# Rebuilding the first graph attention of an eight-stage kernel: order of the adjacency loads, preparation of the values, and the neighbour sums

## Chip, cores and metric

The kernel runs on one core of one Trainium2 chip. The metric is the device time of one execution in microseconds (us), as the median of several runs.

## What is computed

Tokens x (2048 x 128) with a residual pass four graph attentions and four feed-forward blocks, in turn (g0, f0, g1, f1, g2, f2, g3, f3); each works on the layer-normalized tokens. The change is in g0, with four heads of 32 features over a 2048 x 2048 adjacency matrix:

```
x_prime = einsum('nd,hdf->hnf', input, weights) + biases[:, None, :]
S = leaky_relu(s_src[:, :, None] + s_dst[:, None, :], 0.2)
S_masked = where(adj + eye > 0, S, -1e9)
attention = softmax(S_masked, axis=-1)
h = einsum('hij,hjf->hif', attention, x_prime)
```

s_src and s_dst are products of x_prime with two vectors per head. f0 is a small network with one of 16 experts for each of 64 groups of 32 tokens; the other blocks are attentions of one head and mixtures of experts.

## The kernel before

Engines run side by side, ordered by semaphores that the kernel sets and waits on by hand: SyncE (SP) issues loads, TensorE (PE) multiplies, ScalarE (ACT) and VectorE (DVE) work on tiles, GpSimd (POOL) does small sums and indirect DMAs. `at("g0.m1", n)` is the n-th count of a stage's semaphore.

g0 avoids an exponential per pair. exp(leaky_relu(a_i + b_j)) is exp(a_i) exp(b_j) where the sum is positive and exp(0.2 a_i) exp(0.2 b_j) elsewhere. So values weighted by exp(b_j) and by exp(0.2 b_j) are prepared once (`VF`), split into three bf16 parts (`VH`: PARTS = 3), and the sums over neighbours become products of 0/1 masks with them:

- Front: normalization (L1204 to L1213, the reciprocal root on GpSimd, L507), transposes (L655), score products with 8 columns (L668), value products (L675), 16 broadcasts of a row of scores (L686) which ScalarE writes to `ABC` (L1021). A small table for f0 (`routes`, L1234 to L1252) is made on VectorE from TensorE's products L672, L673 and L689; L689 is queued behind the broadcasts.
- Adjacency: 16 row tiles of 1 MB (`in_adjt`) come through two buffers; `masks(upto)` on VectorE makes each a bf16 mask (L1223), with two small operations for the diagonal (L1226, L1227). SyncE's load j waits until mask j - 2 is made.
- Values: VectorE multiplies (L1303), casts to bf16 (L1312) and subtracts (L1318), in two passes over all 16 tiles.
- Neighbour sums over the whole mask, L701: 256 bf16 products of 128x128 by 396 columns, in two rounds of eight row tiles, each tile in a PSUM bank of its own. ScalarE empties the banks (L1052), GpSimd adds the three parts (L531, L532).
- Eight units (4 heads x 2 halves of 1024 rows): for each of 16 tiles j, VectorE makes the mask of positive sums (`M1`, four buffers), 10 of 16 from a ScalarE result (L1037, then L1341), six by itself (L1343); TensorE multiplies it (L718, 8 products of 198 columns) into four banks, which ScalarE empties (L1062); GpSimd combines the sums (`head_out`, L549 to L555) and VectorE takes the reciprocal (L1331). `head_out` is followed by VectorE's reciprocal of the unit before: it stands behind the masks of the next unit.

Beside this, SyncE writes 32 blocks of 2 MB (`blank`) over a DRAM table that f2 needs, and loads f0's expert weights, the first of them when given counts of M1 are reached. In f2, GpSimd scatters 96 tiles of results (L607); VectorE reuses a tile's buffer after the scatter of its pair of tiles.

## Time and profile before

| | us |
|---|---|
| median of 3 runs | 1109.6 |
| the runs | 1101.36, 1109.6, 1109.84 |
| the profiled execution | 1099.21 |
| its span | 1097.5 |
| TensorE / VectorE / ScalarE / GpSimd busy | 818.9 / 616.9 / 404.3 / 272.9 |

The profile is one execution. Its span is the time from the first to the last instruction; 1.7 us lie around it. Times in rows count from the start of the span. PE is TensorE, PEld its weight loads, DVE VectorE, ACT ScalarE, POOL GpSimd, SP SyncE; PEclk is the granted clock of TensorE as a share of 2.4 GHz.

### The profile page before, as it was taken

What the parts mean: (1) busy time and instruction counts of PE and PEld (TensorE: products, weight loads), DVE (VectorE), ACT (ScalarE), POOL (GpSimd) and SP (SyncE); (2) the same over time, 40 slices, a digit from 0 to 9 for tenths busy, and PEclk for the clock granted to TensorE, in tenths of its full rate; (3) what the DMA queues carried; (4) which work ended last, traced back from release to release, by engine and by line L of the source; (5) the groups of instructions that cost most, each with busy time, mean ns of one, the idle gap of its engine ahead of it and who ended that gap; (6) DMA issues with size and microseconds to landing.
All of it is one profiled execution on the core that took longest, in us unless ns stands there. A gap on an engine that the chain in (4) does not pass through costs nothing.

```text
span 1097.5 us, 16120 instructions
## 1 busy us (share of the span) xinstructions
PE 818.9 (75%) x4961; PEld 606.3 (55%) x4965; DVE 616.9 (56%) x1751; ACT 404.3 (37%) x733; POOL 272.9 (25%) x385
## 2 busy tenths in 40 slices
PE   4709885777279967947999955955998717995697
PEld 3404475766259943426677752545996614444475
DVE  4577177888658746644233344655654364654565
...
DMA packets 88703, 138.66 MB, mean 126 GB/s; under 512 B 11986, under 2 KB 35648, under 8 KB 86593
## 3 DMA queue, kind: packets, MB, share of 16 engines
...
## 4 chain that ended last, share of the span: by engine, by line
PE 59%; DVE 16%; POOL 9%; issue 5%; DMA 3%; ACT 3%; SPq 3%; POOLq 0%; DVEq 0%; ACTq 0%
PE ps L791 10%; PE ps L965 8%; PE ps L974 8%; PE ps L739 5%; PE ps L701 4%; POOL arena L549 4%; PE ps L807 3%; PE ps L910 3%; PE ps L655 3%; PE ps L918 3%; DVE arena L1341 2%; DVE arena L1343 2%; DVE ln_stats L1204 2%; POOL ln_rstd L507 2%; PE ps L781 1%
## 5 line engine op out<-in xcount | busy, mean ns | idle before, releaser
L718 PE MATMUL ps<-arena 128*128 (+1 forms) x1024 | 109.2, 271 | 43.0 <-DVE arena L1343 30.1
L1678 DVE SCALAR_TENSOR_TENSOR x_residual<-ps,arena,x_residual 128x128 f32<-128x128 f32 x256 | 72.0, 344 | 103.7 <-PE ps L974 103.7
L718 PEld LDWEIGHTS ps<-arena 128*128 128x128 bf16 x1024 | 97.6, 107 | 54.8 <-issue 24.8
L791 PE MATMUL ps<-arena 128*128 128x512 f32 x256 | 113.4, 606 | 12.1 <-DVE arena L1452 12.1
L974 PEld LDWEIGHTS ps<-arena 128*128 128x128 f32 x768 | 96.4, 193 | 30.3 <-issue 29.6
L1037 ACT ACTIVATE arena<-arena 128x1024 bf16<-128x1024 f32 x80 | 88.1, 1148 | 67.7 <-DVE arena L1341 41.1
L1137 ACT ACTIVATE arena<-ps,arena 128x512 f32<-128x512 f32 x96 | 66.1, 688 | 111.2 <-PE ps L965 110.5
L607 POOL DMA_INDIRECT y_by_token<-arena,x_normed x96 | 94.4, 983 | 38.0 <-issue 19.6
L965 PE MATMUL ps<-x_normed_t,arena 128*128 128x512 f32 x192 | 96.3, 614 | 1.6 <-DVE x_residual L1663 1.6
L974 PE MATMUL ps<-arena 128*128 128x128 f32 x768 | 96.7, 276 | 0.0
L1452 DVE SCALAR_TENSOR_TENSOR arena<-arena,small,mask_t 128x2048 f32<-128x2048 f32 x32 | 75.1, 2351 | 34.5 <-PE ps L791 34.5
L791 PEld LDWEIGHTS ps<-arena 128*128 128x128 f32 x256 | 49.7, 195 | 75.8 <-issue 75.8
L1170 ACT ACTIVATE arena<-ps,arena 128x128 f32<-128x128 f32 x192 | 60.1, 364 | 69.8 <-PE ps L910 66.9
L655 PE MATMUL ps<-identity,x_normed 128*128 128x128 f32 x112 | 29.8, 460 | 72.5 <-DVE x_normed L1213 72.5
L1341 DVE TENSOR_TENSOR arena<-mask_t,arena 128x1024 bf16<-128x1024 bf16 x80 | 65.7, 851 | 29.7 <-ACT arena L1037 25.9
L1110 ACT ACTIVATE arena<-arena,small,scores_u 128x2048 f32<-128x2048 f32 x32 | 66.8, 2093 | 37.9 <-DVE arena L1452 37.9
L701 PE MATMUL ps<-arena,mask_t 128*128 128x396 bf16 x256 | 48.0, 347 | 35.6 <-DVE arena L1312 35.5
L507 POOL TENSOR_TENSOR ln_rstd<-ln_var_eps,minus_half 128x16 f32<-128x16 f32 x7 | 20.5, 2934 | 211.3 <-DVE ln_var_eps L1210 211.3
L1343 DVE SCALAR_TENSOR_TENSOR arena<-arena,scores_ab,mask_t 128x1024 bf16<-128x1024 f32 x48 | 67.3, 1402 | 0.7 <-PE ps L718 0.7
L655 PEld LDWEIGHTS ps<-identity,x_normed 128*128 128x128 f32 x112 | 20.4, 182 | 80.9 <-DVE x_normed L1213 43.3
L910 PE MATMUL ps<-arena 128*128 128x128 f32 x384 | 61.9, 285 | 0.2 <-DVE arena L1593 0.2
L918 PE MATMUL ps<-arena 128*128 128x128 f32 x384 | 59.5, 278 | 0.2 <-ACT arena L1170 0.2
...
## 6 DMA issues: line engine op xcount, KB each, us to landing
x_by_expert<-blank_rows SPq DMA_DIRECT2D x32, 2064.0 KB, 23.5
...
arena<-in_adjt SPq DMA_DIRECT2D x16, 1024.0 KB, 4.9
...
```

The lines of the kernel that those rows point to most:

```text
L607: nc.gpsimd.indirect_dma_start(out=y_tok, out_offset=bass.IndirectOffsetOnAxis(ap=YIDX[:, n:n + 1].bitcast(U32), axis=0), in_=YS[:, b, :], ...
L655: nc.tensor.transpose(PS[:, t // TPC, (t % TPC) * P:(t % TPC + 1) * P], XN[:, t, :], IDENT[:]).then_inc(S(f"{ph}.xnt_ps"), 1)
L701: last = mm(PS[:, i, 0:396].rearrange("p (h s w) -> p h s w", h=HEADS, s=PARTS), MASK[:, j, t * P:(t + 1) * P], VH[:, j, :, :, FH + 1:], s ...
L718: last = mm(PS[:, 4 * ib + i // 2, (i % 2) * 198:(i % 2 + 1) * 198], M1[:, n % M1R if isinstance(n, int) else (ib * T + j) % M1R, i * P:(i ...
L791: last = mm(PS[:, c, :], XV[:, j, :], QT[:, j % 2, c * CH:(c + 1) * CH], start=(j == 0), stop=(j == T - 1))
L910: last = mm(PS[:, 2 + b % 2, k * P:(k + 1) * P], WSLOT[b][:, k * P:(k + 1) * P], XGT[:, b % 2, :], start=True, stop=True)
L918: last = mm(PS[:, 4 + b % 2, 0:D], HTS[:, b % 2, k, :], WSLOT[b][:, W2AT + k * D:W2AT + (k + 1) * D], start=(k == 0), stop=(k == KH - 1))
L965: mm(PS[:, 2 * (s % 2) + k, :], M["w1"][:, b, k * P:(k + 1) * P], XNT[:, c * CH:(c + 1) * CH], start=True, stop=True).then_inc(S(f"{ph}.h_ ...
L974: last = mm(PS[:, 4 + s % 2, t * P:(t + 1) * P], M["ht"][:, s % 2, k, t * P:(t + 1) * P], M["w2"][:, b, k, :], start=(k == 0), stop=(k == ...
L1037: A(REACH[:, f % 4, :], ABC[:, h, ib * HB:(ib + 1) * HB], ACT.Relu, bias=NB[:, j, h:h + 1], scale=-BIG).then_inc(S("g0.reach"), 1)
L1341: V.tensor_tensor(M1[:, n % M1R, :], MASK[:, j, ib * HB:(ib + 1) * HB], REACH[:, at_far % 4, :], ALU.is_gt).then_inc(S("g0.m1"), 1)
L1343: V.scalar_tensor_tensor(M1[:, n % M1R, :], ABC[:, h, ib * HB:(ib + 1) * HB], AB[:, j, 4 + h:5 + h], MASK[:, j, ib * HB:(ib + 1) * HB], AL ...
```

## The change

- Order of loads: the adjacency tiles are issued by SyncE right behind x; the weights of g0 and f0's routes are issued by ScalarE. `ADJ_OF` gives each tile one of four buffers: two lie in the still unused last quarter of `MASK`, one in the arena, one in `XN`, which is free after the transposes.
- Front: the score weights stand as 8 more columns beside the value weights, so a product has 136 columns and the score products go; the broadcasts use four banks that are free earlier; the table for f0 is made ahead of them.
- Values: four groups of four tiles. VectorE multiplies (`weigh`), ScalarE casts the high part, VectorE subtracts for the middle one (`middle`), GpSimd takes the high part off (`rest`), VectorE subtracts for the low one (`low`). Masks are made between the groups. ScalarE's other broadcasts stand between its casts.
- Neighbour sums: round one as before (eight row tiles); of round two, four row tiles are multiplied in turn with unit 0 and four with unit 1. ScalarE empties the banks of a unit and of these sums ahead of the next unit. Units go through the heads of the first half, then of the second.
- Blank writes: 14, 4, 3, 3 ahead of f0 and 8 behind, instead of 12, 5, 5, 4 and 6 (and one small one), gated by units 5, 6, 7 instead of 2, 4, 6. In f2, a buffer is reused after all eight scatters of its half of the ring.

```
+VG = 4
+ADJ_OF = [0, 1, 2, 0, 1, 3, 2, 0, 1, 3, 2, 0, 3, 2, 3, 2]
...
-        REACH = region(4 * HB // 2, at=vf_at + M1R * HB // 2).bitcast(BF16).rearrange("p (r n) -> p r n", r=4)
-        NB = region(T * HEADS, at=vf_at + M1R * HB // 2 + 2 * HB).rearrange("p (t h) -> p t h", t=T)
+        M1 = region(M1R * HB // 2).bitcast(BF16).rearrange("p (r n) -> p r n", r=M1R)
+        NB = region(T * HEADS).rearrange("p (t h) -> p t h", t=T)
+        REACH = XN[:].rearrange("p t d -> p (t d)").bitcast(BF16).rearrange("p (r n) -> p r n", r=4)
...
+        late = MASK[:, 12:16, :].rearrange("p t n -> p (t n)").bitcast(I32)
+        ADJ = [late[:, 0:N], late[:, N:2 * N], region(N).bitcast(I32), XN[:].rearrange("p t d -> p (t d)").bitcast(I32)]
...
+            for j in range(T):
+                before = [k for k in range(j) if ADJ_OF[k] == ADJ_OF[j]]
+                if before:
+                    sp.wait_ge(*at("mask", before[-1] + 1))
+                elif ADJ_OF[j] == 3:
+                    sp.wait_ge(*at("g0.xnt_ps", T))
+                load(ADJ[ADJ_OF[j]], dram["adjt"][j * P:(j + 1) * P, :], f"adj{ADJ_OF[j]}")
             attention_weights(1)
             load(b3row[:], dram["g3_b"].partition_broadcast(P), "w_g3")
...
+                sp.wait_ge(*at("g0.m1", (HEADS + h + 1) * T))
                 experts0(first, last)
-                blank((17, 22, 26)[h])
+                blank((18, 21, 24)[h])
             sp.wait_ge(*at("x_done", 1))
...
-                nc.gpsimd.tensor_tensor(dst, dst, src[:, :, 2, :], ALU.add).then_inc(S("g0.rm"), 1)
+            for v in range(T // VG):
+                pool.wait_ge(*at("g0.mid", v + 1))
+                own = VF[:, v * VG:(v + 1) * VG]
+                nc.gpsimd.tensor_tensor(own, own, VH[:, v * VG:(v + 1) * VG, :, 0, :], ALU.subtract).then_inc(S("g0.rest"), 1)
...
-                    head_out(h, ib)
+            mask_sums(0, TH)
+            mask_sums(TH, TH + 4)
+            head_out(0, 0)
+            mask_sums(TH + 4, T)
+            for n in range(1, 2 * HEADS):
+                head_out(n % HEADS, n // HEADS)
...
             pe.wait_ge(*at("g0.xnt", NC))
-            pe.wait_ge(*at("g0.wa", 2))
-            for t in range(T):
-                last = mm(PS[:, 6, t * 8:(t + 1) * 8], XNT[:, t * P:(t + 1) * P], WA[:], start=True, stop=True)
-            last.then_inc(S("g0.ab_ps"), 1)
...
-                last = mm(PS[:, t // TPC, (t % TPC) * P:(t % TPC + 1) * P], XNT[:, t * P:(t + 1) * P], w0cat[:], start=True, stop=True)
-                if t % TPC == TPC - 1:
+                last = mm(PS[:, t // 3, (t % 3) * 136:(t % 3 + 1) * 136], XNT[:, t * P:(t + 1) * P], w0cat[:], start=True, stop=True)
+                if t % 3 == 2 or t == T - 1:
                     last.then_inc(S("g0.hx_ps"), 1)
...
+            pe.wait_ge(*at("f0.slots", 1))
+            mm(PS[0:1, 7, P:P + SLOTS], RG[0:GROUPS, :], ROHS[0:GROUPS, :], start=True, stop=True).then_inc(S("f0.table_ps"), 1)
...
-                        pe.wait_ge(*at("g0.hx", n + 1))
-                    else:
+                    if n == 1:
+                        pe.wait_ge(*at("f0.tables", 2))
+                    elif n in (2, 3):
+                        pe.wait_ge(*at("g0.hx", 6))
+                    elif n >= 4:
                         pe.wait_ge(*at("g0.abc", n - 3))
-                    mm(PS[:, n % 4, :], WA1B[:, h, :], XNT[:, c * CH:(c + 1) * CH], start=True, stop=True).then_inc(S("g0.abc_ps"), 1)
-
-            pe.wait_ge(*at("f0.slots", 1))
...
+            for j in range(T):
+                pe.wait_ge(*at("mask0", j + 1))
+                pe.wait_ge(*at("g0.vh", j // VG + 1))
+                for i in range(TH):
+                    mask_sum(j, i, i)
+
+            def head_sum(n, h, j, half):
+                pe.wait_ge(*at("g0.m1", n * T + j + 1))
+                for i in range(TH):
+                    last = mm(PS[:, 4 * half + i // 2, (i % 2) * 198:(i % 2 + 1) * 198], M1[:, j % M1R, i * P:(i + 1) * P],
+                              VH[:, j, h, :, :] if isinstance(h, int) else VH[:, j, bass.ds(h, 1), :, :],
+                              start=(j == 0 and i % 2 == 0), stop=(j == T - 1), skip_group_check=True)
+                last.then_inc(S("g0.m1_used"), 1)
+
+            pe.wait_ge(*at("g0.mask_copied", 4))
+            for j in range(T):
+                head_sum(0, 0, j, 0)
+                if j == 0:
+                    pe.wait_ge(*at("g0.mask_copied", TH))
+                for i in range(4):
+                    mask_sum(j, TH + i, 4 + i)
+            pe.wait_ge(*at("g0.mask_copied", TH + 4))
+            for j in range(T):
+                head_sum(1, 1, j, 1)
+                if j == 0:
+                    pe.wait_ge(*at("g0.copied", 1))
+                for i in range(4):
+                    mask_sum(j, TH + 4 + i, i)
+            pe.wait_ge(*at("g0.mask_copied", T))
+            for j in range(T):
+                head_sum(2, 2, j, 0)
+            pe.wait_ge(*at("g0.copied", 2))
+            for j in range(T):
+                head_sum(3, 3, j, 1)
+            with pe.Fori(0, HEADS // 2) as q:
+                for half in range(2):
+                    n = q * 2 + HEADS + half
+                    pe.wait_ge(*at("g0.copied", n - 1))
                     for j in range(T):
-                        n = (2 * h + ib) * T + j
...
+
+            load(w0t[:], dram["w0t"], "w_g0")
+            load(phi0[:], dram["phi0"], "w_g0")
+            load(bias0t[:], dram["bias0t"], "w_g0")
+            load(RIDI[0:GROUPS, :], dram["f0_route"].rearrange("(g a) -> g a", a=1), "w_routes")
+            load(w0cat[:, 0:D], dram["w0cat"], "w_g0")
...
             A(AU[:, :, 4:8], AU[:, :, 4:8], ACT.Exp, scale=-REST).then_inc(S("g0.uv"), 1)
+            act.wait_ge(*at("f0.tables", 2))
+            for v in range(T // VG):
+                act.wait_ge(*at("g0.vf", v + 1))
+                nc.scalar.copy(VH[:, v * VG:(v + 1) * VG, :, 0, :], VF[:, v * VG:(v + 1) * VG]).then_inc(S("g0.high"), 1)
+                abc(3 * v + 4, 3 * v + 7)
...
+            reach(4)
+            mask_sums(0, TH, 0, 0)
+            reach(len(BY_SCALAR) + 6)
+            act.wait_ge(*at("g0.rm", TH))
+            head_sums(0)
+            mask_sums(TH, TH + 4, 4, 4)
+            reach(2 * len(BY_SCALAR) + 6)
+            act.wait_ge(*at("g0.rm", TH + 4))
+            head_sums(1)
+            act.wait_ge(*at("g0.weighed", 1))
+            mask_sums(TH + 4, T, 0, 0)
             act.wait_ge(*at("g0.rm", T))
-            reach(len(BY_SCALAR))
-            for n in range(2 * HEADS):
-                ib = n % 2
+            for n in range(2, 2 * HEADS):
                 if n + 1 < 2 * HEADS:
                     reach((n + 2) * len(BY_SCALAR))
-                act.wait_ge(*at("g0.m1_used", (n + 1) * T))
...
+                if ph == "g0":
+                    masks(2)
...
             masks(3)
             routes()
+            masks(4)
...
+            for c in range(6):
+                n = min(3, T - 3 * c)
+                V.tensor_tensor(HX[:, 3 * c:3 * c + n, :], PS[:, c, 0:n * 136].rearrange("p (t c) -> p t c", t=n)[:, :, 0:D],
+                                bias0[:].rearrange("p (a d) -> p a d", a=1).to_broadcast([P, n, D]), ALU.add).then_inc(S("g0.hx"), 1)
+            table()
...
+            dve.wait_ge(*at("g0.hx", 6))
+            masks(6)
+            dve.wait_ge(*at("g0.uv", 2))
             hx4 = HX.rearrange("p t (h f) -> p t h f", h=HEADS)
...
+            def weigh(v):
+                own = slice(v * VG, (v + 1) * VG)
+                for br in range(2):
+                    vcol = AV[:, own, 4 * br:4 * br + 4].rearrange("p t (h a) -> p t h a", a=1)
+                    V.tensor_tensor(VF[:, own, :, br * (FH + 1):br * (FH + 1) + FH], hx4[:, own], vcol.to_broadcast([P, VG, HEADS, FH]), ALU.mult)
+                    last = V.tensor_copy(VF[:, own, :, br * (FH + 1) + FH], AV[:, own, 4 * br:4 * br + 4])
+                last.then_inc(S("g0.vf"), 1)
+
+            def middle(v):
+                own = slice(v * VG, (v + 1) * VG)
+                dve.wait_ge(*at("g0.vf", v + 1))
+                dve.wait_ge(*at("g0.high", v + 1))
+                V.tensor_tensor(VH[:, own, :, 1, :], VF[:, own], VH[:, own, :, 0, :], ALU.subtract).then_inc(S("g0.mid"), 1)
+
+            def low(v):
+                own = slice(v * VG, (v + 1) * VG)
+                dve.wait_ge(*at("g0.mid", v + 1))
+                dve.wait_ge(*at("g0.rest", v + 1))
+                V.tensor_tensor(VH[:, own, :, 2, :], VF[:, own], VH[:, own, :, 1, :], ALU.subtract).then_inc(S("g0.vh"), 1)
+
+            weigh(0)
+            weigh(1)
+            middle(0)
+            weigh(2)
+            masks(8)
+            middle(1)
+            low(0)
+            weigh(3)
+            middle(2)
+            low(1)
+            masks(10)
+            middle(3)
+            low(2)
+            masks(12)
+            low(3)
+            masks(T)
             dve.wait_ge(*at("g0.abc", HEADS * NC))
...
+            for half in range(2 * HEADS):
+                h, ib = half % HEADS, half // HEADS
...
+                                           MASK[:, j, ib * HB:(ib + 1) * HB], ALU.is_gt, ALU.mult).then_inc(S("g0.m1"), 1)
+                if half:
```

## Rows read from the trace of the kernel before

**Rows 1.** Busy table cut by stretch: busy us per engine, clock, DMA share, GB/s

```profile
50.00:84.00 34.00, 0.00 (x0) 0.00 (x0) 26.05 (x52) 0.69 (x4) 0.00 (x0) 0.55 0.75 276
168.00:206.50 38.50, 27.48 (x256) 24.80 (x256) 32.70 (x35) 25.09 (x28) 18.09 (x17) 0.87 0.95 298
```

**Rows 2.** Timeline, 0 to 62 us: start, duration, engine, line, idle before in brackets

```profile
9.48 51.17 SPq L352 DMA_DIRECT2D arena<-in_adjt  x9
...
10.73 3.17 DVE L1204 BATCH_NORM_STATS2 ln_stats<-x_residual 128x6 f32<-128x128 f32 x16
...
28.58 6.04 PE L675 MATMUL ps<-w_cat,x_normed_t 128*128 128x128 f32 x32
...
48.67 0.27 DVE L1251 SCALAR_TENSOR_TENSOR arena<-ps,arena 1x112 f32<-1x112 f32 x1 [8.13 <-PE ps L689]
```

**Rows 3.** Groups of instructions, shapes apart, 0 to 140 us: count, busy, mean ns, idle

```profile
L1223 DVE TENSOR_SCALAR mask_t<-arena 128x2048 bf16<-128x2048 int32 x16 | 19.6, 1223 | 13.0 <-DMA arena<-in_adjt 13.0
...
L1318 DVE TENSOR_TENSOR arena<-arena 128x2112 f32<-128x2112 f32 x4 | 9.4, 2354 | 0.1
```

**Rows 4.** Timeline, 62 to 150 us

```profile
84.09 48.13 PE L701 MATMUL ps<-arena,mask_t 128*128 128x396 bf16 x256 [35.45 <-DVE arena L1312]
...
108.71 0.10 PEld L701 LDWEIGHTS ps<-arena,mask_t 128*128 128x128 bf16 x1 [0.19 <-ACT arena L1052]
...
136.97 7.56 PE L718 MATMUL ps<-arena 128*128 128x198 bf16 x56 [4.75 <-ACT arena L1052]
...
144.54 6.34 ACT L1037 ACTIVATE arena<-arena 128x1024 bf16<-128x1024 f32 x6 [6.15 <-POOL arena L532]
```

**Rows 5.** Busy table cut by stretch, around round one and after the pause

```profile
84.00:90.00 6.00, 5.91 (x24) 2.89 (x25) 3.10 (x6) 0.00 (x0) 0.00 (x0) 0.68 0.61 205
90.00:96.00 6.00, 6.00 (x36) 3.25 (x34) 2.95 (x5) 0.00 (x0) 0.00 (x0) 1.00 0.94 323
137.00:144.00 7.00, 7.00 (x52) 6.52 (x53) 3.00 (x3) 1.39 (x4) 6.52 (x13) 0.61 1.06 366
```

**Rows 6.** SyncE's timeline, 0 to 345 us: DMA issues

```profile
87.15 72.26 SPq L352 DMA_DIRECT2D x_by_expert<-blank_rows  x13
168.28 0.38 SPq L352 DMA_DIRECT2D arena<-in_f_wr  x1
...
206.60 0.38 SPq L352 DMA_DIRECT2D arena<-in_f_wr  x1
```

**Rows 7.** DMA issues by line, 0 to 345 us: size and median us to landing

```profile
arena<-in_adjt SPq DMA_DIRECT2D x16, 1024.0 KB, 4.9
```

**Rows 8.** VectorE's timeline, 155 to 194 us

```profile
156.59 1.29 DVE L1341 TENSOR_TENSOR arena<-mask_t,arena 128x1024 bf16<-128x1024 bf16 x2
157.79 1.28 DVE L1343 SCALAR_TENSOR_TENSOR arena<-arena,scores_ab,mask_t 128x1024 bf16<-128x1024 f32 x1
...
164.39 2.15 DVE L1343 SCALAR_TENSOR_TENSOR arena<-arena,scores_ab,mask_t 128x1024 bf16<-128x1024 f32 x1
```

**Rows 9.** Who waited for whom, 137 to 290 us: us in total, times, longest

```profile
DVE rden L1331 <- POOLq L551: 20.3, 7, 2.9
```

**Rows 10.** Timeline, 262 to 345 us

```profile
261.69 3.28 POOL L549 TENSOR_TENSOR arena<-arena 128x528 f32<-128x528 f32 x2
...
276.22 2.21 PE L718 MATMUL ps<-arena 128*128 x24 [0.24 <-DVE arena L1343]
...
277.86 1.64 ACT L1062 COPY arena<-ps 128x396 f32<-128x396 f32 x4
...
281.76 1.78 DVE L1341 TENSOR_TENSOR arena<-mask_t,arena 128x1024 bf16<-128x1024 bf16 x1
...
296.76 3.18 DVE L1204 BATCH_NORM_STATS2 ln_stats<-x_residual 128x6 f32<-128x128 f32 x16
...
317.53 0.69 DVE L1377 TENSOR_TENSOR arena<-arena 128x514 f32<-128x514 f32 x1 [6.20 <-DMA arena<-in_f_wr]
```

**Rows 11.** Instructions on y_by_token: ns min/median/max, first and last start

```profile
L607 POOL DMA_INDIRECT y_by_token<-arena,x_normed x96: 982/983/994, 760.1 to 882.9; - x96
```

245 lines of the change are left out of this document (89 added, 156 removed).

## The prediction

> **What bounds the kernel now.** I read the busy table cut at the stage borders first, then the timeline of the first 300 us, then who waits for whom. The attention ahead of the first feed-forward block ends at 296.8 of 1097.5 us [rows 10]. TensorE does nothing from 50 to 84 us, VectorE works there 26.05 of 34 us, DMA is busy 0.75 [rows 1]. The timeline shows three parts. The front: normalization from 10.73, scores, value product (6.04 us), broadcasts; VectorE waits 8.13 us, to 48.67, for the small routing product that stands behind the broadcasts [rows 2]. Then adjacency: 16 loads through two buffers, the first issued at 9.48 [rows 2], 13.0 us of VectorE waits for them, and among them the split of the values into three bf16 parts, about 24 us of VectorE, 9.4 of them L1318 [rows 3]. TensorE starts the neighbour sums at 84.09, turns to round two at 108.7 and ends it at 132.2 [rows 4]. Third, eight units (head, half) of 16 masks. TensorE begins them at 136.97, ScalarE is held until 144.54 by GpSimd [rows 4]. From there a pair of units takes 38.3 us: SyncE's weight loads are released at 168.28 and 206.60 [rows 6]. In a pair VectorE is busy 32.70 of 38.5 us, TensorE 27.48 [rows 1]; the rest of VectorE is a wait of 2.90 us a unit ahead of the reciprocal, 20.3 us in seven [rows 9]. So a unit is bound by VectorE and GpSimd's chain behind it, with some 5.4 us of TensorE free.
>
> **The change, part by part.** Times are since the span's start.
>
> Start. Adjacency loads follow x at once, at about 2 to 3.5 us instead of 9.48; the weights of this stage and the route go to ScalarE's queue. No row shows a DMA issued from ScalarE. Bounds: if it issues and lands like SyncE's, the weights come as now, and the normalization starts at 10.7, or at 9; if up to 4 MB of x and adjacency at some 330 GB/s [rows 5] must pass first, at 14. I take 11, nearest to the present start, and keep +3 for the range. Two masks (1.65 us each: 1.22 [rows 3] and two small diagonal operations) move into the 3 us in which VectorE waits for the reciprocal root: +0.4. The score products (4.5 us of TensorE) go; their 8 columns ride in the value product, 6.04 us [rows 2] by 136/128. Values are ready at 31.2 instead of 34.6. Masks 2 and 3 (3.3 us) and the routing (3.7) lie beside that. Then scores, six additions of 0.55, the routing table and small operations, 6.2 us: VectorE is at 37.4, and the 8.13 us are gone, since the routing product now stands ahead of the broadcasts.
>
> Adjacency and values. VectorE has from 37.4 on 12 masks (19.8 us) and four groups. A group is two products of 512 columns (0.6 each, scaled from 2.35 us for 2112 [rows 3]), 0.3 of small copies, and two subtractions of 1056 columns (1.2 each): 3.9, four make 15.6 where now about 24 stand. ScalarE casts 1056 columns in 1.1 (six of its 1024-column operations take 6.34 [rows 4]). GpSimd subtracts: two of 528 columns take 3.28 [rows 10], so 3.3 for a group. Laid out in the written order: masks 4 and 5 to 40.8; three groups' first steps and masks 6 and 7 between them; the last group is weighed at 53.7. ScalarE's cast and last three broadcasts (0.7 each) follow it: 57.4. That chain, not the masks, lets TensorE start, as TensorE waits for all sixteen broadcasts.
>
> GpSimd beside VectorE. An operation of VectorE takes 2.15 beside it and 1.28 alone; without it a unit is 13.2 us (10 operations at a spacing of 0.60, 6 at 1.20) [rows 8], with some 9 us of GpSimd it is 16.3 (half of 32.70 [rows 1]): 0.34 us lost per us of GpSimd. Two of the four group subtractions lie ahead of 53.7, 6.6 us, so the bounds are 0 (never met) and 6.6 (VectorE stopped wholly). I take the unit's ratio, as its operations are of the same kind: +2, start at 59. The Trainium skill (SBUF — State Buffer, "Who interferes with whom") says that a VectorE instruction with two SBUF inputs and a GpSimd instruction that reads SBUF shut each other out for the whole instruction. By that the change's new GpSimd work could cost the full 6.6 and the start would be at 64; the single 2.15 agrees with it, the ratio of a whole unit is a third of it.
>
> The last loads need masks to free buffers: masks 12 to 15 go through two buffers, and a load lands 4.9 us after its issue [rows 7]. I get masks 14 and 15 at 74 and 76, with GpSimd's share 78. Round one is 128 products of 0.167 us (36 in 6.00 at clock 1.00), 21.3, and 1.9 for a first stretch at the lower level (0.68 granted in the first 6 us, of 1.2 and 2.4 GHz, after idling) [rows 5]: 59 to 82.4, just behind the last masks. Now it ends at 108.5: 26.1 earlier.
>
> Units. Round two (23.5 us alone now) is put half into unit 0, half into unit 1. TensorE then does 128 head products a unit (24 in 2.21, 0.092 each [rows 10]: 11.7) and 64 of 0.167 (10.7): 22.4 us, more than VectorE's 13 to 16, so these two are bound by TensorE. Ahead of units 1 and 2 TensorE waits until ScalarE has emptied eight banks: four take 1.64 [rows 10], four more likewise, less its own last 0.7: about 3.0 each. Unit 0 runs 83.3 to 105.7, unit 1 108.7 to 131.1, unit 2 from 134.1 with four masks ready, 12 at 1.13: 147.7. Unit 3: 16.3, to 164.0, with no wait at a reciprocal ahead of it, since GpSimd has ended unit 0 and 1 by then. Units 4 to 7 as now, 19.15 each: 240.6. From the end of round one that is 158.2 us. Now the last mask ends at 283.6 [rows 10], 175.1 after round one: 16.9 less, about half of it up to the end of unit 1 (now 168.3, then 134.1) and half in units 2 and 3. **Sum: 26.1 + 16.9 = 43 us.**
>
> Behind it. GpSimd's tail to 296.8 is unchanged. The feed-forward block waits 6.20 us for its weights, until 317.53 [rows 10]; GpSimd's gather is ready 0.7 later, so a load that is late costs in full after 2 to 3 us. The blank writes ahead of them on SyncE's queue are 24 instead of 26 and are gated at the ends of units 4, 5, 6 (183.3, 202.4, 221.6) instead of 1, 3, 5. At 5.6 us each (13 in 72.26 [rows 6]) with 2.3 to 3 us of expert weights a batch, 4, 3 and 3 of them end at 208, 228, 248; the weights are asked for at 254. Cost 0, covered by 6 us of empty queue and then the 2 to 3. The scatter's coarser count (8 writes instead of 2) lets VectorE run eight tiles ahead of GpSimd instead of fourteen; GpSimd sets that pace (983 ns a write, 96 of them [rows 11]) and I take 0, of 0 to 5. The rest of the program is untouched.
>
> The profiled execution took 1099.21 us: 1056. The three runs shown are 1101.4, 1109.6 and 1109.8; their median lies 10.4 above the profiled one, and from it the same sum gives 1067. I take **1062**, between.
>
> **Rivals.**
> 1. *The front gives back less.* Weights late behind adjacency (+3), GpSimd stopping VectorE wholly (+4.6 ahead of the start), the two-buffer end of the adjacency later (+4). Round one ends near 94, gain 31: 1068 to 1079. For it: 2.15 against 1.28; against it: VectorE still has idle places there. The Trainium skill (DMA: Bandwidth & Descriptors, "Queues, rings and completion order") says that a DMA engine takes turns between queues packet by packet; by it the small loads wouldn't stand behind 4 MB and the +3 falls away. No row here has two such queues at once.
> 2. *The gain turns into a wait for the feed-forward weights.* If blank writes take 7 us, the ten gated ones end at 262, 8 after the request: some 5 us lost, 1061 to 1072. For: SyncE's queue is nearly full up to there; against: 5.6 was measured on a full queue.
> 3. *Slower: TensorE's clock.* TensorE now works from 59 to 131 with hardly a rest. Were it granted the lower level throughout, round one would take 42.6 and units 0 and 1 44.8 each: +66 against 43, 1109.6 + 23 = 1133; it decides from two thirds of that stretch on. Against: full work was granted 1.00 in 90 to 96, and the low figures (0.68, 0.61) stand right behind pauses [rows 5].
> 4. *No effect.* TensorE, bound by order, does unit 0 and 1 no faster than round two and the units now, and masks stay bound by loads: within 1%. Against: the 13.0 us of load waits and the 8.13 fall by order alone.
> 5. *More.* Weights at 9 us, no stops by GpSimd, no half clock at the start: 50 and more, 1048 to 1059.
>
> **How the numbers follow.** Forecast (gain 36 to 48) 0.58; rival 1 0.18; rival 2 0.07; rival 3 0.03; rival 4 0.04; rival 5 0.10. The range 1046 to 1080 holds the forecast, rivals 1, 2 and 5, and the 10 us between profiled run and median. The forecast alone gives 1051 to 1074. A change of under 1% (11 us) can't be told from none here. Faster 0.93, same 0.04, slower 0.03.
>
> **What would show it.** Round one starts near 59 and ends near 82; in units 0 and 1 TensorE is over 90% busy and VectorE waits for it; two pauses of 3 us ahead of units 1 and 2; from unit 3 on 19.15 us and the 2.9 us waits as now; last mask near 241, the block's end near 254; the wait for feed-forward weights still near 6 us. Wrong would be: the broadcasts end well behind the last weighing, VectorE waits for adjacency more than 6 us after 40, a low clock in units 0 and 1, or a longer wait for the weights.

## Result and the profile after

The changed kernel takes **1069.23 us** (median of 4 runs, 1067.93 to 1073.73) against 1107.37 (1101.36 to 1109.84) for the kernel before: ratio 0.967, 95% interval 0.962 to 0.972, so 32 to 42 us less. The prediction was 1062 in 1046 to 1080. The profiled execution of after took 1073.73 us (span 1072.0), that of before 1099.21.

The first statistics of each block's normalization give a ruler through both programs:

| stage | before, us | after, us | moved |
|---|---|---|---|
| first normalization starts | 10.73 | 12.05 | +1.3 |
| first attention ends | 296.76 | 265.83 | -30.9 |
| first feed-forward block | 92.7 | 91.3 | -1.4 |
| second attention (untouched) | 97.1 | 101.1 | +4.0 |
| second feed-forward block (untouched) | 150.5 | 153.1 | +2.6 |
| all behind it (untouched) | 460.4 | 460.6 | +0.2 |

The changed stage gives back 30.9 us where the sum said 43. The two profiles differ by 25.5 us and the medians by 38.1. The gap between 30.9 and 25.5 lies in the two untouched stages behind, and it goes with the granted clock. The cut by stages shows it (columns: stretch, its length, busy us of TensorE, its weight loads, VectorE, ScalarE, GpSimd, granted clock, DMA share, GB/s). Before:

```profile
389.44:409.44 20.00, 11.58 (x54) 8.54 (x54) 10.21 (x62) 3.03 (x6) 3.28 (x2) 0.64 0.08 21
487.00:637.00 150.00, 133.72 (x737) 98.77 (x737) 52.05 (x237) 49.95 (x73) 2.96 (x1) 0.89 0.06 15
```

and after:

```profile
357.09:377.09 20.00, 11.58 (x51) 10.09 (x51) 8.85 (x53) 2.51 (x5) 2.90 (x1) 0.56 0.08 21
458.00:611.00 153.00, 136.25 (x736) 101.00 (x736) 52.52 (x236) 49.91 (x73) 3.10 (x2) 0.87 0.06 14
```

The program is the same there; 0.56 is granted instead of 0.64, and 0.87 instead of 0.89. In the fourteen profiles of this document, the second feed-forward block takes 150.4 to 150.5 us at 0.89 or 153.1 to 153.2 at 0.87, whatever the kernel. So the ruler of single stages below is trusted to some 2 us inside the first attention and to some 5 us over the whole program.

**Front and values.** Timeline of after, 0 to 62 us (start, duration, engine, line, operation; in brackets the idle time before and its releaser). It answers to [rows 2, 3].

```profile
3.37 0.45 ACTq L1033 DMA_DIRECT2D bias<-in_bias  x1
...
11.71 0.41 DVE L1312 COPY arena<-bias_t 32x512 f32<-32x512 f32 x1 [2.69 <-DMA bias<-in_bias]
26.08 3.97 PE L679 MATMUL ps<-w_cat,x_normed_t 128*128 128x136 f32 x32
...
36.57 1.22 DVE L1253 TENSOR_SCALAR mask_t<-mask_t 128x2048 bf16<-128x2048 int32 x1
...
44.94 2.57 POOL L526 TENSOR_TENSOR arena<-arena 128x1056 f32<-128x1056 f32 x1 [11.94 <-DVE arena L1360]
...
45.37 2.18 DVE L1353 COPY arena<-scores_v 128x16 f32<-128x16 f32 x1
...
48.07 0.17 DVE L1353 COPY arena<-scores_v 128x16 f32<-128x16 f32 x1
...
52.72 3.13 POOL L526 TENSOR_TENSOR arena<-arena 128x1056 f32<-128x1056 f32 x1 [5.20 <-DVE arena L1360]
53.73 2.67 DVE L1352 TENSOR_TENSOR arena<-arena,scores_v 128x512 f32<-128x512 f32 x1
...
56.40 0.68 DVE L1352 TENSOR_TENSOR arena<-arena,scores_v 128x512 f32<-128x512 f32 x1
...
58.40 3.14 POOL L526 TENSOR_TENSOR arena<-arena 128x1056 f32<-128x1056 f32 x1 [2.55 <-DVE arena L1360]
59.42 3.21 DVE L1253 TENSOR_SCALAR mask_t<-mask_t 128x2048 bf16<-128x2048 int32 x1
60.08 4.14 PE L700 MATMUL ps<-arena,mask_t 128*128 128x396 bf16 x12 [8.12 <-ACT arena L1052]
```

The bias row, the last of the five small loads that VectorE waits for, is issued at 3.37 and lands 8.3 us later; the normalization is queued behind that wait. Then the path runs as laid out: VectorE free at 36.57, round one from 60.08. Each of GpSimd's subtractions of 1056 columns stops one operation of VectorE: a copy of 16 columns takes 2.18 instead of 0.17, a product 2.67 instead of 0.68, a mask 3.21 instead of 1.22. The fourth, also a mask, is in the next lines. Two microseconds each, four times.

**Adjacency's end and round one's end.** Timeline of after, 62 to 120 us; it answers to [rows 4].

```profile
65.99 3.14 POOL L526 TENSOR_TENSOR arena<-arena 128x1056 f32<-128x1056 f32 x1 [4.45 <-DVE arena L1360]
...
67.00 3.22 DVE L1253 TENSOR_SCALAR mask_t<-arena 128x2048 bf16<-128x2048 int32 x1
...
79.41 1.23 DVE L1253 TENSOR_SCALAR mask_t<-x_normed 128x2048 bf16<-128x2048 int32 x1 [2.65 <-DMA x_normed<-in_adjt]
...
82.55 1.23 DVE L1253 TENSOR_SCALAR mask_t<-arena 128x2048 bf16<-128x2048 int32 x1 [1.42 <-DMA arena<-in_adjt]
...
84.03 0.23 DVE L1257 TENSOR_TENSOR mask_t<-mask_t,identity_bf 128x128 bf16<-128x128 bf16 x1
...
84.30 4.27 ACT L1074 ACTIVATE x_normed<-arena 128x1024 bf16<-128x1024 f32 x4 [24.27 <-DVE mask_t L1257]
84.32 1.58 PE L700 MATMUL ps<-arena,mask_t 128*128 128x396 bf16 x8 [0.23 <-DVE mask_t L1257]
...
88.47 3.20 ACT L1081 COPY arena<-ps 128x396 f32<-128x396 f32 x8
...
90.16 1.50 PE L714 MATMUL ps<-arena 128*128 128x198 bf16 x8 [4.25 <-ACT arena L1081]
...
117.01 1.50 PE L714 MATMUL ps<-arena 128*128 128x198 bf16 x8 [2.99 <-ACT arena L1081]
```

The last mask is there at 84.26, 6 us after the forecast. Two more things follow from it: ScalarE, told to start its additions only when all 16 masks are ready, does four of them (4.27 us) before it copies round one's sums, and TensorE stands 4.25 us ahead of unit 0.

**Units.** The busy table of after, cut at units 0, 1, 2 and at two later units; it answers to [rows 1, 5].

```profile
90.00:114.00 24.00, 23.78 (x192) 17.50 (x192) 14.08 (x16) 15.17 (x18) 9.14 (x14) 0.94 1.05 328
117.00:141.00 24.00, 23.99 (x192) 18.00 (x192) 16.11 (x17) 11.62 (x11) 12.87 (x14) 0.93 1.06 358
144.00:160.00 16.00, 13.10 (x123) 11.42 (x124) 13.79 (x14) 8.03 (x8) 11.09 (x13) 0.89 1.06 346
197.80:236.10 38.30, 27.05 (x256) 24.16 (x256) 32.51 (x35) 25.08 (x28) 17.90 (x16) 0.85 1.05 339
```

TensorE is full in units 0 and 1, and the last row is the pair of [rows 1] unchanged. Later lines of after's timeline, which answer to [rows 9, 10]:

```profile
178.66 0.20 DVE L1389 RECIPROCAL rden<-arena 128x8 f32<-128x8 f32 x1 [2.90 <-POOLq L555]
...
255.52 0.20 DVE L1389 RECIPROCAL rden<-arena 128x8 f32<-128x8 f32 x1 [2.90 <-POOLq L555]
...
265.83 3.18 DVE L1264 BATCH_NORM_STATS2 ln_stats<-x_residual 128x6 f32<-128x128 f32 x16
...
268.27 1.18 SPq L354 DMA_DIRECT2D arena<-in_f_wr  x2
...
287.79 0.77 DVE L1435 TENSOR_TENSOR arena<-arena 128x514 f32<-128x514 f32 x1 [7.40 <-DMA arena<-in_f_wr]
```

The period is 19.13 us (19.45 in the last unit), the wait at the reciprocal 2.90, and the feed-forward weights are waited for 7.40 us, 1.2 more than in [rows 10].

### The profile page after: what moved, and what is told of

Same layout as the page of the kernel before. It is cut to its first block, busy times and chain, and to the rows that moved or that the text cites. A ratio compares the mean times of both kernels' runs of the same rounds, so it can differ in the third digit from the quotient of the medians.

```text
span 1072.0 us, 16046 instructions
## 1 busy us (share of the span) xinstructions
PE 815.4 (76%) x4933; PEld 602.7 (56%) x4933; DVE 616.6 (58%) x1734; ACT 408.3 (38%) x738; POOL 293.2 (27%) x389
## 3 DMA queue, kind: packets, MB, share of 16 engines
q0 software_dynamic: 4096, 4.25, 1.2%
## 4 chain that ended last, share of the span: by engine, by line
PE 57%; DVE 17%; POOL 9%; issue 6%; DMA 6%; ACT 4%; SPq 1%; POOLq 0%; ACTq 0%; DVEq 0%
PE ps L811 11%; PE ps L985 8%; PE ps L994 8%; PE ps L759 5%; PE ps L714 3%; POOL arena L553 3%; PE ps L827 3%; DMA y_by_token<-arena,x_normed 3%; PE ps L662 2%; PE ps L930 2%; PE ps L700 2%; PE ps L938 2%; DVE arena L1399 2%; PE ps L801 2%; DVE ln_stats L1264 2%
## 5 line engine op out<-in xcount | busy, mean ns | idle before, releaser
L714 PE MATMUL ps<-arena 128*128 128x198 bf16 (+1 forms) x1024 | 110.0, 266 | 38.6 <-DVE arena L1401 22.6
L1074 ACT ACTIVATE x_normed<-arena 128x1024 bf16<-128x1024 f32 x80 | 89.3, 1151 | 82.9 <-DVE arena L1399 55.6
L994 PE MATMUL ps<-arena 128*128 128x128 f32 x768 | 96.7, 276 | 0.0
L505 POOL TENSOR_TENSOR ln_rstd<-ln_var_eps,minus_half 128x16 f32<-128x16 f32 x7 | 21.4, 3064 | 215.0 <-DVE ln_var_eps L1270 215.0
L1399 DVE TENSOR_TENSOR arena<-mask_t,x_normed 128x1024 bf16<-128x1024 bf16 x80 | 66.6, 854 | 19.1 <-PE ps L714 17.9
L930 PE MATMUL ps<-arena 128*128 128x128 f32 x384 | 61.3, 283 | 11.3 <-DVE arena L1651 11.3
L700 PE MATMUL ps<-arena,mask_t 128*128 128x396 bf16 x256 | 54.7, 357 | 8.4 <-ACT arena L1052 8.1
L1662 DVE COPY arena<-ps 128x128 f32<-128x128 f32 x96 | 27.9, 291 | 56.6 <-PE ps L938 38.6
## 6 DMA issues: line engine op xcount, KB each, us to landing
arena<-in_f_w SPq DMA_DIRECT2D x96, 257.0 KB
```

What stands on the lines that cost most here:

```text
L700: last = mm(PS[:, bank, 0:396].rearrange("p (h s w) -> p h s w", h=HEADS, s=PARTS), MASK[:, j, t * P:(t + 1) * P], VH[:, j, :, :, FH + 1:] ...
L714: last = mm(PS[:, 4 * half + i // 2, (i % 2) * 198:(i % 2 + 1) * 198], M1[:, j % M1R, i * P:(i + 1) * P], VH[:, j, h, :, :] if isinstance( ...
L930: last = mm(PS[:, 2 + b % 2, k * P:(k + 1) * P], WSLOT[b][:, k * P:(k + 1) * P], XGT[:, b % 2, :], start=True, stop=True)
L994: last = mm(PS[:, 4 + s % 2, t * P:(t + 1) * P], M["ht"][:, s % 2, k, t * P:(t + 1) * P], M["w2"][:, b, k, :], start=(k == 0), stop=(k == ...
L1074: A(REACH[:, f % 4, :], ABC[:, h, ib * HB:(ib + 1) * HB], ACT.Relu, bias=NB[:, j, h:h + 1], scale=-BIG).then_inc(S("g0.reach"), 1)
L1399: V.tensor_tensor(M1[:, n % M1R, :], MASK[:, j, ib * HB:(ib + 1) * HB], REACH[:, at_far % 4, :], ALU.is_gt).then_inc(S("g0.m1"), 1)
```

## Experiments

Twelve runs were made in three groups of four, as the table has them, each group beside its own runs of the kernel before (medians 1109.46, 1105.17 and 1104.98). "Block" is the time from the first normalization's start to the end of the first attention, in the profile.

| run | us, median | ratio to before, 95% | normalization starts | block's end | block |
|---|---|---|---|---|---|
| after, again | 1076.02 | 0.971 (0.967 to 0.976) | 15.72 | 270.18 | 254.5 |
| rounds apart | 1080.74 | 0.972 (0.968 to 0.977) | 12.37 | 273.67 | 261.3 |
| two buffers | 1073.12 | 0.966 (0.961 to 0.971) | 13.04 | 268.58 | 255.5 |
| loads late | 1077.84 | 0.971 (0.968 to 0.975) | 10.39 | 267.43 | 257.0 |
| VectorE subtracts | 1073.82 | 0.972 (0.968 to 0.976) | 12.16 | 264.96 | 252.8 |
| subtraction left out | 1063.40 (1 run) | none | 12.32 | 258.97 | 246.7 |
| reach early | 1068.83 | 0.968 (0.963 to 0.972) | 13.47 | 264.88 | 251.4 |
| reciprocals late | 1073.65 | 0.971 (0.967 to 0.975) | 11.90 | 262.39 | 250.5 |
| reciprocals late, light | 1073.53 | 0.972 (0.968 to 0.975) | 11.95 | 262.73 | 250.8 |
| normalization first | 1069.84 | 0.967 (0.963 to 0.971) | 8.98 | 264.81 | 255.8 |
| combined | 1061.37 | 0.961 (0.958 to 0.965) | 8.99 | 252.21 | 243.2 |
| combined, light | 1060.58 | 0.959 (0.955 to 0.963) | 9.02 | 252.21 | 243.2 |

The intervals are 4 us wide to each side, so single parts are weighed by the block of their profile, where after is 253.8 and 254.5 in two executions, and the totals only say whether they contradict.

The block has two parts of different sharpness. From the start of the normalization to the start of unit 2, the four profiles in which nothing of this was changed (after, after again and the two with late reciprocals alone) show 132.0, 132.4, 133.4 and 133.8 us. From there to the block's end it is 121.5 to 122.2 us in all that have after's reciprocals, rounds apart left aside. So one profile can't tell a difference of under 2 us in the first part from none.

### The parts of the change

**After, again** (no edit).

> The changed kernel once more, to see what of a difference is the kernel and what the execution. Theory (the two profiled executions differ by clock in the stages behind): the first attention ends within 1 us of 265.8 and the two stages behind f0 (101.1 and 153.1 us in the trace of after, 97.1 and 150.5 in that of before) move by some us with the granted clock alone. Rival (the change costs the later stages 6.6 us): they stay at 101.1 and 153.1. Time 1066 to 1074.

Measured 1076.02, block 254.5, but the normalization began at 15.72:

```profile
15.38 0.41 DVE L1312 COPY arena<-bias_t 32x512 f32<-32x512 f32 x1 [5.44 <-DMA bias<-in_bias]
```

The same program, the same issue at 3.4 us, and the small loads land 3.7 us later than in the first profile. When they land sets the block's end (270.18, not within 1 us of 265.8), hardly its length. The two stages behind the first feed-forward block took 98.9 and 150.4 us, not 101.1 and 153.1 again: they move with the execution, and nothing speaks for a cost of the change there.

**Rounds apart**: round two and units 0, 1, 2 one behind the other, as in the kernel before; the rest as after.

```diff
+            for j in range(T):
+                for i in range(TH):
+                    if j == 0:
+                        pe.wait_ge(*at("g0.mask_copied", i + 1))
+                    mask_sum(j, TH + i, i)
...
-                for i in range(4):
-                    mask_sum(j, TH + i, 4 + i)
...
-                for i in range(4):
-                    mask_sum(j, TH + 4 + i, i)
```

> The changed kernel with the second round of neighbour sums whole again, ahead of unit 0; nothing else undone. Theory (the interleaving gives TensorE's free time to round two): round two stands alone for 23 us, units 0 and 1 fall from 24 to 16 us each and the two pauses of 3 us go, so the block ends about 23 + 4 - 16 - 3 = 8 to 12 us later, near 275. Rival (units 0 and 1 are stretched by as much as round two took): within 2 us of 265.8.

Block 261.3 against 253.8 and 254.5: **interleaving is worth 7 us**. The cut of this kernel shows where it would lie: in round two, VectorE does nothing.

```profile
91.00:116.00 25.00, 24.90 (x128) 12.44 (x128) 0.00 (x0) 3.84 (x10) 7.08 (x18) 0.93 1.06 330
```

It isn't 25 us, since the units that take in round two grow to 24 us of TensorE's time and each ends in a pause of 3. Round two and units 0 and 1 last 58.8 us here, up to the start of unit 2 (91.03 to 149.82), and 53.8 in after (90.16 to 144.00): that gives 5.0. Behind unit 2 this kernel waits 2.90 us at the reciprocal, where after doesn't wait at all; unit 2 itself is 0.9 shorter.

**Two buffers** at a time for the adjacency instead of four: tiles 0 to 11 through the first two, 12 to 15 through the others.

```diff
-ADJ_OF = [0, 1, 2, 0, 1, 3, 2, 0, 1, 3, 2, 0, 3, 2, 3, 2]
+ADJ_OF = [0, 1, 0, 1, 0, 1, 0, 1, 0, 1, 0, 1, 2, 3, 2, 3]
```

> The changed kernel with two adjacency buffers at a time (tiles 0 to 11 through the first two, 12 to 15 through the other two); loads still go right behind x. Theory (four buffers bring the tiles ahead of VectorE): VectorE waits for adjacency 10 to 15 us in the preparation instead of 4, round one ends 5 to 10 us later, block's end 271 to 276. Rival (the order of the work and the earlier loads alone did it): within 2 us of 265.8.

Block 255.5, 1.1 to 1.8 us longer, which one profile doesn't tell from nothing; total the same. The 10 to 15 us of waits that the theory had aren't there: VectorE waits for adjacency 4.7 us in all, 4.1 in after. Four buffers are nearly worthless here: most masks are no longer waited for once they lie between value steps, and the last four go through two buffers in both.

**Loads late**: the small weights first, issued by SyncE instead of ScalarE, and the adjacency behind them.

```diff
+            load(w0cat[:, 0:D], dram["w0cat"], "w_g0")
+            load(w0t[:], dram["w0t"], "w_g0")
+            load(phi0[:], dram["phi0"], "w_g0")
...
+            attention_weights(1)
...
             for j in range(T):
```

> The changed kernel with the old order of loads: all small weights on SyncE's queue first, adjacency behind them at about 9.5 us. Theory (front is bound by VectorE and by the wait for the small weights that now share the DMA engines with 3 MB of adjacency): normalization starts at 10.7 instead of 12.05, and the block ends within 2 us of 265.8, rather earlier. Rival (early loads carry the gain): masks 0 to 3 are late, block's end 4 to 8 us later.

Start 10.39, block 257.0: it begins 1.7 to 5.3 us sooner and loses 2.6 to 3.3 us of it. Total 1077.84, after in the same group 1076.02, no difference. What it loses is at VectorE's waits for adjacency: 2.4 us for the first two tiles, where after has none, and 2.54 instead of 1.42 for the last. **Early adjacency loads are worth nothing in sum as the kernel stands**, as they make the normalization wait.

### The price of GpSimd

**VectorE subtracts** the middle part itself.

```diff
-            for v in range(T // VG):
-                pool.wait_ge(*at("g0.mid", v + 1))
-                own = VF[:, v * VG:(v + 1) * VG]
-                nc.gpsimd.tensor_tensor(own, own, VH[:, v * VG:(v + 1) * VG, :, 0, :], ALU.subtract).then_inc(S("g0.rest"), 1)
...
+                V.tensor_tensor(VF[:, own], VF[:, own], VH[:, own, :, 0, :], ALU.subtract).then_inc(S("g0.rest"), 1)
```

> The changed kernel with the group subtraction taken from GpSimd and done by VectorE (four operations of 1.2 us more on VectorE). Theory (each GpSimd operation stops one operation of VectorE for 2 us, 8 us in four): 8 gained, 4.8 paid, masks done about 3 us sooner than 84.2, block's end near 263. Rival (the three engines in parallel are worth their price): block's end 2 to 5 us later than 265.8.

**Subtraction left out**: the same without VectorE's line too, so that the values' middle part isn't subtracted ahead of the low one.

> The changed kernel without the subtraction of the high part ahead of the low one, on any engine: the third part of the values is then not the remainder. It prices GpSimd beside VectorE alone. Theory (one operation stopped per GpSimd operation): VectorE's stretched operations (2.18, 2.67, 3.21, 3.22 us) return to their own length and masks are done 4 to 8 us sooner than 84.2, as far as loads let them. Rival (0.34 us per us of GpSimd, as I predicted): 3 to 4 us sooner.

Left out, the block is 246.7: **7.1 us** shorter than after's (7.8 than after again's). Done on VectorE it is 252.8, 1.0 to 1.7 less than on GpSimd, which isn't clear of the spread. So giving this work to a third engine bought nothing. VectorE does the four subtractions in 1.25 us each, 5.0 in all, where GpSimd's stopped it for 8.0. Of these 3.0 us only 1.3 reach the last mask (82.92 instead of 84.26), since it now waits longer for its load, 2.69 us instead of 1.42:

```profile
81.21 1.23 DVE L1249 TENSOR_SCALAR mask_t<-arena 128x2048 bf16<-128x2048 int32 x1 [2.69 <-DMA arena<-in_adjt]
```

In the profile without the subtraction the last mask starts at 76.35 instead of 82.55, and the last two wait for their loads all the same. Unit 0 starts at 83.96 instead of 90.16:

```profile
72.91 1.23 DVE L1249 TENSOR_SCALAR mask_t<-x_normed 128x2048 bf16<-128x2048 int32 x1 [2.67 <-DMA x_normed<-in_adjt]
...
76.35 1.23 DVE L1249 TENSOR_SCALAR mask_t<-arena 128x2048 bf16<-128x2048 int32 x1 [1.73 <-DMA arena<-in_adjt]
...
83.96 0.85 PE L710 MATMUL ps<-arena 128*128 128x198 bf16 x8 [1.48 <-ACT arena L1077]
```

The masks are done 4.4 us ahead of round one's end (78.07 and 82.48), and so ScalarE's additions are out of the way of its copies: of the 6.2 us by which unit 0 starts sooner, 2.8 are a pause of 1.48 instead of 4.25. The 7.1 us can't be added to what the next change gives.

### The pauses and the reciprocals

**Reach early**: ScalarE's first four additions wait for 15 masks instead of 16.

```diff
-            act.wait_ge(*at("mask0", T))
+            act.wait_ge(*at("mask0", T - 1))
```

> The changed kernel with ScalarE's first four results for unit 0 made as soon as mask 14 is done (their buffers lie where tile 14 was loaded) rather than after mask 15. Theory (they stand ahead of the eight evacuations and cost TensorE 2.6 of its 4.25 us pause): the pause ahead of unit 0 falls to about 1.6 us, block's end near 263.2. Rival (TensorE waits for something else there): pause stays near 4.2.

The additions now run ahead of mask 15 and the copies right behind round one:

```profile
83.18 4.26 ACT L1074 ACTIVATE x_normed<-arena 128x1024 bf16<-128x1024 f32 x4 [21.33 <-DVE mask_t L1257]
...
87.76 3.24 ACT L1081 COPY arena<-ps 128x396 f32<-128x396 f32 x8 [0.31 <-PE ps L700]
...
89.48 0.85 PE L714 MATMUL ps<-arena 128*128 128x198 bf16 x8 [0.52 <-ACT arena L1081]
```

The pause is 0.52 instead of 4.25, the first eight products take 0.85 instead of 1.50 (granted clock 1.00 in the first 3 us of the unit, 0.51 in after), and the block is 2.4 to 3.1 us shorter.

**Reciprocals late**: each reciprocal moves from behind the masks of the next unit to behind four masks of the unit after that, so that GpSimd has its sums ready.

```diff
+                    if j == 4 and half > 1:
+                        recip(half - 2)
...
-                if half:
-                    recip(half - 1)
+            recip(2 * HEADS - 2)
```

> The changed kernel with each unit's reciprocal moved from behind the masks of the next unit to behind the fourth mask of the unit after that. Theory (2.90 us of VectorE's 19.15 a unit are a wait for GpSimd and nothing else): units 4 to 6 take 16.3 us instead of 19.1, block's end 9 to 12 us earlier, near 255. Rival (ScalarE or GpSimd's chain sets the unit): the wait shows up at masks or evacuations, block's end within 3 us of 265.8.

The period falls to 17.93 us, not to 16.2 (19.13 less 2.90), and the block to 250.5. From the start of unit 2 on it is 117.1 us instead of 121.8, 4.8 less, and 117.0 in the light form below. All waits at the reciprocals but those behind the last masks are gone; the timeline of this kernel shows what came for it (VectorE and GpSimd in one unit):

```profile
191.42 4.54 POOL L553 TENSOR_TENSOR arena<-arena 128x528 f32<-128x528 f32 x3 [6.29 <-ACT arena L1086]
191.53 2.14 DVE L1403 SCALAR_TENSOR_TENSOR arena<-arena,scores_ab,mask_t 128x1024 bf16<-128x1024 f32 x1
...
195.32 1.72 DVE L1403 SCALAR_TENSOR_TENSOR arena<-arena,scores_ab,mask_t 128x1024 bf16<-128x1024 f32 x1
196.03 2.55 POOL L553 TENSOR_TENSOR arena<-arena,scores_u 128x264 f32<-128x264 f32 x2
...
198.66 1.07 POOL L554 TENSOR_TENSOR arena<-arena 128x264 f32<-128x264 f32 x1
199.06 1.76 DVE L1403 SCALAR_TENSOR_TENSOR arena<-arena,scores_ab,mask_t 128x1024 bf16<-128x1024 f32 x1
```

In after, GpSimd's 264-column operations run in VectorE's wait (175.76 to 178.66):

```profile
176.41 1.36 POOL L553 TENSOR_TENSOR arena<-arena,scores_u 128x264 f32<-128x264 f32 x2
177.84 0.74 POOL L554 TENSOR_TENSOR arena<-arena 128x264 f32<-128x264 f32 x1
```

Two took 1.36 us there and one 0.74. Now they run beside its work, take 2.55 and 1.07, and the operations of VectorE next to them take 1.72 and 1.76 instead of 1.27. **Of 2.90 us a unit, 1.7 were given back**: the wait had been the time in which the two engines kept out of each other's way.

The total hardly tells (1073.65), and the first feed-forward block lasts 97.9 us instead of 91.3 (93.3 in after again). Its weights stand behind blank rows on SyncE's queue:

```profile
262.50 2.19 SPq L354 DMA_DIRECT2D arena<-in_f_wi  x1
...
267.49 6.90 SPq L354 DMA_DIRECT2D arena<-in_f_wr  x2
...
293.07 0.70 DVE L1436 TENSOR_TENSOR arena<-arena 128x514 f32<-128x514 f32 x1 [9.37 <-DMA arena<-in_f_wr]
```

The last weights are there 30.7 us after the block's end, in after 22.0. That is the wait of the second rival. It isn't tied to an earlier end of the block: VectorE subtracts and reach early, which end 1 us before after, have such a stalled issue (5.11 and 5.18 us, weights 26 us after the end), two buffers has one of 3.76 though it ends 2.8 us later, and normalization first (1.0 us before after) has none.

**Reciprocals late, light** puts it to the test.

```diff
-                blank((18, 21, 24)[h])
+                blank((15, 16, 17)[h])
```

> Reciprocals two halves later, as in late_recip, and of the writes of blank rows 17 instead of 24 stand on SyncE's queue ahead of f0's weights (7 of 2064 KB each, some 5.5 us each, move behind them). Theory: in late_recip f0's weights stood behind blank rows: their issue stalled (2.19 and 6.90 us), the last of them came 30.7 us after the block's end where after has 22.7, and f0 lasted 97.9 us for 91.3. Without those writes ahead, the last weights come 22 to 23 us after the block's end, f0 lasts 91 to 92 us, and the kernel takes 5 to 7 us less than late_recip: 1067 to 1069. Rival: the longer f0 has to do with something else (the clock, the earlier end as such): f0 stays at 95 to 98 us and the time at 1071 to 1075. Second rival: the seven writes moved behind delay f0's own transfers or f2: f0 is short, the total not below late_recip.

```profile
265.18 1.00 SPq L354 DMA_DIRECT2D arena<-in_f_wr  x2
...
285.13 0.69 DVE L1436 TENSOR_TENSOR arena<-arena 128x514 f32<-128x514 f32 x1 [7.82 <-DMA arena<-in_f_wr]
```

The issue no longer stalls and the last weights come 22.4 us after the block's end: that the writes ahead make the weights late is shown. But the feed-forward block lasts 94.1, not 91 to 92, and the median is 1073.53: **the theory's gain of 5 to 7 us in the total isn't there.** In the profiles this kernel is 6.8 us below reciprocals late (spans of 1066.8 and 1073.6), in the medians 0.1. Of the 6.8, only 3.8 lie in the feed-forward block. Another 3.5 lie behind the second one, in stages that neither kernel changes: the last attention took 100.1 us in reciprocals late at a granted clock of 0.86, and 96.9 here at 0.87. Besides, the two profiled executions lie at opposite ends of their runs (1075.33 of 1073.19 to 1075.33, and 1068.53 of 1068.53 to 1074.56). What becomes of the 3.8 in the medians stays open.

### Together

**Normalization first**: VectorE waits for the bias behind the statistics, not ahead of them.

```diff
...
+                    dve.wait_ge(*at("w_g0", 16 * 5))
+                    V.tensor_copy(bias0tb, ...)
```

> Only the copy of the bias by VectorE, with its wait for the small loads, moves from ahead of the normalization to behind its statistics. Theory: the normalization now starts when x is there, 10.4 to 10.8 us, and not 11.9 to 15.7; the broadcasts behind still wait for the weights, and the neighbour sums stand behind the value products, so 1 to 2 us of it reaches the block's end where the loads are on time (as in after) and up to 5 where they are late: the total 1 to 2 us below after (1067 to 1071). Rival: the wait goes to the value product or to the copy of the bias, which now stands between statistics and rstd: nothing gained.

```profile
8.98 3.17 DVE L1264 BATCH_NORM_STATS2 ln_stats<-x_residual 128x6 f32<-128x128 f32 x16
```

The start is 3.07 us sooner than in after, the block's end 1.02. VectorE reaches its first weighing early and waits there 2.14 us for ScalarE, in after 0.96; so the last two masks start only 1.6 and 1.7 us sooner. They wait 2.62 and 1.28 us for the adjacency, as in after (2.65 and 1.42). Total 1069.84; 1 to 2 us can't be told at this interval.

**Combined** takes normalization first, VectorE subtracts, reach early and reciprocals late; **combined, light** moves the seven blank writes as well.

> As combined_light, but with all 24 blank writes ahead of f0's weights. Theory: the block ends some 7 to 9 us before that of after, SyncE's queue is still full of blank rows then, the last weights of f0 come about 30 us after the block's end and f0 lasts 97 to 99 us: 1066 to 1070, 6 or 7 us above combined_light. Rival: f0's length doesn't hang on these writes: no difference between the two.

> All changes that gave something, together: the subtraction of the middle part on VectorE, the reach waiting for 15 masks, the reciprocals two halves later, the normalization not waiting for the bias, and 17 blank writes ahead of f0's weights instead of 24. Theory: the parts add as far as they touch different stretches: start 1 to 2, subtraction 1, reach 2.5, reciprocals 3.5 in the block, f0 kept at 91 to 92 us: 8 to 10 us below after, 1059 to 1063. Rival: the parts overlap (a wait removed at unit 0 is given back by masks that are late anyway) or f0 takes it back: 1065 to 1070.

The block ends at 252.21 in both, 13.6 us before after's; combined takes 1061.37, **combined, light 1060.58**. Against the kernel before that is 0.959 (0.955 to 0.963), where after has 0.967 (0.962 to 0.972) and after again 0.971 (0.967 to 0.976): some 9 us faster than after, the intervals just touching, and 13 by the second set. The block's end moved more than the 7 to 9 us expected, and more than the 6.3 us that the four parts moved it one by one; as each of those holds a spread of 2 us, how far the parts help each other stays open. In after unit 0 begins at 90.16, in combined at 82.46:

```profile
82.46 0.85 PE L710 MATMUL ps<-arena 128*128 128x198 bf16 x8 [0.52 <-ACT arena L1077]
```

7.7 of the 13.6 us lie ahead of it and 5.9 behind, 5.3 of them from unit 2 on, where the reciprocals are (4.8 in reciprocals late). The last weights of the feed-forward block are waited for until 278.43 in combined and 273.61 in the light one (26.2 and 21.4 us after the block's end), and the feed-forward block lasts 94.7 and 93.2. The totals lie within 1 us of each other where 6 or 7 were expected. Weights that come 4.8 us later made the feed-forward block 1.5 us longer; in the total nothing of it is seen, as the rival had it.

## Why the prediction was right, and where it wasn't

The time and the direction came as forecast, 7 us above the value and inside the range. Inside the changed stage, 30.9 us came of 43, so several terms of the sum failed: the price of GpSimd up to the last masks (3.5 us), the pause ahead of unit 0 (3.4), the low clock at the start of units 0 and 1 (3.0) and unit 2 (2.0). By steps, predicted then measured in the profile of after:

- **Start**: 11, measured 12.05 (8.3 us for the bias to land from ScalarE's queue), and 15.72 in another execution. The range had +3. The Trainium skill (DMA: Bandwidth & Descriptors, "Queues, rings and completion order") has a DMA engine take turns between queues packet by packet; by it the +3 was to fall away. The trace bears that out only in part. In after some 2.9 MB had moved by 12.0 us (243 GB/s from the start), of 4.4 asked for, so the small load did pass some of the other queue's; in the second execution 4.4 MB had moved by 15.4 us (285 GB/s), which is all that was asked for, and it passed none. It came up to 5 us after the start that the kernel before had.
- **VectorE at 37.4**: 36.57. The value product took 3.97 us instead of the 6.4 reckoned, which made up for the start. That was luck: the row it was scaled from (28.58 to 34.62 in before) ran at a granted clock of 0.61, and the product of after (26.08 to 30.05) at 1.00.
- **Round one starts at 59**: 60.08. Right, by two errors against each other: GpSimd cost 4.0 us ahead of it and not 2, and the broadcasts' chain was quicker.
- **Masks 14 and 15 at 76 to 78**: 80.9 and 84.3. This is the first step that failed. I priced GpSimd at 0.34 us per us of its work, read from a whole unit, kept 6.6 us as a bound only, and let the last masks carry 2 us, for two of the four subtractions. Measured are 8.0 us in four stops for 12.0 us of GpSimd, and 7.1 in the block when the work is left out. The Trainium skill (SBUF — State Buffer, "Who interferes with whom") says that whichever of the two starts first shuts the other out for its whole instruction; the trace agrees with it four times out of four, 2.0 us each. The ratio of a unit is lower, since there 2.1 us of GpSimd's work fall into VectorE's wait, and the three operations ahead of it, 4.54 us together, cost VectorE 2.0. Rival 1 had the full stop as its second reason, with 6.6 us ahead of the start, where it was 4.0.
- **Round one ends at 82.4, unit 0 from 83.3**: 85.9 and 90.16. 3.5 us come with the last masks. The other 3.4 are a wait that I overlooked: ScalarE's first additions wait for mask 15 and stand ahead of the copies; reach early shows that it costs 2.4 to 3.1 us.
- **Units 0 and 1, 22.4 each with pauses of 3.0**: 23.8 and 24.0, pauses 2.99 and 2.98. The pauses were exact; the units began at the lower level behind each pause (granted 0.51 from 90.16 to 93.20 and 0.50 from 117 to 120; 8 products in 1.50 us, 0.85 in full swing): 3.0 us in the two. The sum had such a stretch for round one and none here. Their clock of 0.94 and 0.93 leaves nothing of rival 3.
- **Unit 2 in 13.6**: 15.6. VectorE's operations took some 3.6 us longer there than alone (1.62 to 1.76 for 1.27, 1.79 for 0.68), beside 11.09 us of GpSimd that weren't counted. **Unit 3 in 16.3**: 16.2. **Units 4 to 7 in 19.15**: 19.13 (the last 19.45), the wait at the reciprocal 2.90 as now, and the tail behind the last mask 13.2 as now.
- **Weights of the feed-forward block as now**: wait 7.40 for 6.20, block 1.4 us shorter. Rival 2 wasn't there in after. Its stalled issue appeared in six of the twelve later profiles, with ends of the block from 13.6 us sooner to 2.8 later than after's, and not at all with 17 blank writes ahead. In these six the weights came 24.3 to 30.7 us after the block's end and the feed-forward block took 91.8 to 97.9 us; in the others 21.4 to 22.4, and 92.4 to 94.1.
- **The scatter at no cost**: VectorE's waits for it rose from 1.8 to 18.0 us, while the third feed-forward block, which holds it, took 211.99 us for 211.92. Right.

So 12 us missed are 6.9 up to unit 0, 3.0 in units 0 and 1, and 2.0 in unit 2. In its size the result is rival 1's (gain 31, 1068 to 1079), and its reason of a VectorE stopped wholly by GpSimd was right. But it didn't come by rival 1's route: that had round one end near 94, and it ended at 85.9; 8.4 of the 12 us were lost behind it. That the median lies nearer to the forecast than the block does is no merit of the sum: it was made on a profile of before that was 8 us below its median.

In the forecast 26.1 us were put down to the front and 16.9 to the units; measured are 22.6 and 8.3. The front gains hardly by the earlier loads (nothing in sum) or the four buffers (at most 1.8 us). What is left is the order (values between masks, the routing product ahead of the broadcasts), the score products that are gone, ScalarE's share of the casts and the value product at full clock; no run takes these back one by one, so how the 22.6 us divide among them is not shown. Of the whole, 7 us are the interleaving.
